# Attention and FFN block on one core: q and k as scaled fp16 pairs, keys kept in SBUF

### What is the reference?

```python
def xattn(x, z, Wq, Wkv, Wo):                      # x: 32x256x256, z: 32x77x128
    Q = (x @ Wq.T).reshape(B, xN, 16, 16)
    KV = (z @ Wkv.T).reshape(B, zN, 2, 16, 16)
    K, V = KV[:, :, 0], KV[:, :, 1]
    attn = softmax(einsum('bqhd,bkhd->bhqk', Q, K) * SCALE)
    O = einsum('bhqk,bkhd->bqhd', attn, V).reshape(B, xN, 256)
    return O @ Wo.T

def ffn(x, Ws1, Ws2, W1, W2, Wr):
    out_shared = square(relu(xf @ Ws1)) @ Ws2      # 256 -> 128 -> 256
    rw = softmax(top_2(xf @ Wr))
    prob = trunc(einsum('tk,tke->te', rw, onehot)) # not zero only where a weight is 1
    out_routed = ...                               # 8 experts, weighted by prob
    return out_shared + out_routed

x = x + xattn(layernorm(x), ctx_512, Wq, Wkv, Wo)
x = x + ffn(layernorm(x), Ws1, Ws2, W1, W2, Wr)
```

### What was edited?

q, k, their stacks and the negated maxima become fp16 (2 bytes), q and k still as a high and a low part. So that they fit fp16, each is divided by a power of two found on the chip: for q from a bound by the columns of `wq` (with a square root on POOL), multiplied into `wq`; for k from a bound by the largest entries of z and `wk`, applied where the keys leave PSUM. The product of both scales goes into the exponentials' scale, and the maxima row carries 2^-15 in `mh` against 2^15 in `kst`. The high and low keys stay in SBUF in `kth` and `ktl`, POOL writes `kbd` from `kth`, and the load of `kT` for each batch is gone. The keys' first part is projected as before but leaves PSUM only after the key scale, which needs all of z; the load of the rest of z moves ahead of the second batch's x, and `wq` ahead of `ident`. `kbd` of the first batch is written one step later on POOL. The value scale is found as before, by the same helper functions.

The diff, cut to its core (tiles and semaphores of the scales, and the dropped `bitcast` calls elsewhere, are left out; `bound_sums` are single columns of `psA` and `M0`):

```diff
@@ -21,6 +21,8 @@
...
 VTOP = 14
+QTOP = KTOP = 13
+MTOP = 15
 PARTS = 3
...
@@ -105,8 +107,8 @@
-    kt_d = nc.dram_tensor("kt_scratch", (2 * P, PARTS, NB * NK), FP32, kind="Internal").ap()
-    qt_d = nc.dram_tensor("qt_scratch", (2, (H + 2) * HD, PARTS, S), FP32, kind="Internal").ap()
+    kt_d = nc.dram_tensor("kt_scratch", (2 * P, PARTS, NB * NK), FP16, kind="Internal").ap()
+    qt_d = nc.dram_tensor("qt_scratch", (2, (H + 2) * HD, PARTS, S), FP16, kind="Internal").ap()
     ctx = ExitStack()
...
@@ -135,13 +137,13 @@
...
         mask = sb("mask", [P, NBLK])
-        k_out = X[:, NT - 40:NT, :].rearrange("p n c -> p (n c)")[:, 0:4 * NB * NK].bitcast(FP32R)
-        kth, ktl = (k_out[:, n * 2 * NB * NK:(n + 1) * 2 * NB * NK].rearrange("p (h c) -> p h c", h=2) for n in range(2))
-        kT = sb("kT", [P, 2, 2, NK])
+        kth = sb("kth", [P, 2, NB * NK], FP16)
+        ktl = sb("ktl", [P, 2, NB * NK], FP16)
         headmask = sb("headmask", [P, 8])
-        kbd = sb("kbd", [P, 2, 2, 8 * NK], FP32R)
-        kst = sb("kst", [P, 2, NSL, P], FP32R)
-        qst = sb("qst", [P, 2, NSL, S], FP32R)
+        kbd = sb("kbd", [P, 2, 2, 8 * NK], FP16)
+        kst = sb("kst", [P, 2, NSL, P], FP16)
+        qst = sb("qst", [P, 2, NSL, S], FP16)
         st1 = sb("st1", [P, 2, 6])
...
@@ -155,22 +157,27 @@
...
         mhalf = sb("mhalf", [P, 2])
+        ones_half = sb("ones_half", [P, 1])
         meanw = sb("meanw", [P, P])
...
         xnT = sb("xnT", [P, 2, S])
-        qh = sb("qh", [P, 2, 2, S], FP32R)
-        ql = sb("ql", [P, 2, 2, S], FP32R)
+        qh = sb("qh", [P, 2, 2, S], FP16)
+        ql = sb("ql", [P, 2, 2, S], FP16)
         nm = sb("nm", [P, 2, H])
-        mh = sb("mh", [H, S], FP32R)
+        mh = sb("mh", [H, S], FP16)
         vf = sb("vf", [P, NBLK, HD])
...
         zmax = sb("zmax", [P, 1])
-        zwide = sb("zwide", [P, P])
-        wmax = sb("wmax", [P, 1])
-        bound = sb("bound", [P, 1])
+        wmax = sb("wmax", [P, 4])
+        bound_of = sb("bound_of", [P, 4])
+        bound = sb("bound", [P, 3])
+        qscale = sb("qscale", [P, 3])
+        kscale = sb("kscale", [P, 2])
+        sscale = sb("sscale", [P, 1])
         vscale = sb("vscale", [P, 2])
...
@@ -270,10 +279,10 @@
...
             load_x0(0)
-            for dst, src in ((ident[:, :], ident_d), (wq[:, :, :], wq_d)):
+            for dst, src in ((wq[:, :, :], wq_d), (ident[:, :], ident_d)):
                 sp.dma_start(dst, src).then_inc(query_consts_in, DMA)
+            sp.dma_start(z[:, z0:NB, :], z_d[:, z0:NB, :]).then_inc(z_rest_in, DMA)
             load_x0(1)
-            sp.dma_start(z[:, z0:NB, :], z_d[:, z0:NB, :]).then_inc(z_rest_in, DMA)
             for dst, src in ((sel[MROW:P, :], sel_d), (mask[:, :], mask_d), (headmask[:, :], headmask_d),
...
@@ -286,37 +295,29 @@
...
                 sp.wait_ge(ktl_ready if n == 2 else kth_ready, 2 * c1)
-                sp.dma_start(dst[:, :, n, :], src[:, :, c0 * KC:c1 * KC].bitcast(FP32)).then_inc(kt_stored, DMA)
+                sp.dma_start(dst[:, :, n, :], src[:, :, c0 * KC:c1 * KC]).then_inc(kt_stored, DMA)
             store_keys(0, 0)
             store_keys(0, 1)
-            sp.wait_ge(kt_stored, 2 * DMA)
             kt_rows = kt_d.rearrange("r n (b k) -> (r n) b k", k=NK).rearrange("(i r) b k -> r i b k", r=HR)
-            kt_high = kt_d[:, 0, :].rearrange("(h p) (b k) -> p h b k", p=P, k=NK)
-            def load_kT(b):
-                sp.dma_start(kT[:, b.par, :, :], kt_high[:, :, bass.ds(b.index(), 1), :].rearrange("p h b k -> p h (b k)")
-                             ).then_inc(kT_in[b.par], DMA)
             def load_kst(b):
...
                     src = kt_rows[:, head:head + 3 * (n - 1) + 1:3, bass.ds(b.index(), 1), k0:k0 + c1 - c0]
-                    sp.dma_start(kst[r:r + HR, b.par, first:first + 2 * (n - 1) + 1:2, c0:c1].bitcast(FP32),
+                    sp.dma_start(kst[r:r + HR, b.par, first:first + 2 * (n - 1) + 1:2, c0:c1],
                                  src.rearrange("r i b k -> r i (b k)")).then_inc(kst_in[b.par], DMA)
...
                 sp.dma_start(qt_d[b.par, 0:H * HD, n, :].rearrange("(h p) q -> p h q", p=P),
-                             part[:, b.par, :, :].bitcast(FP32)).then_inc(qt_stored[b.par], DMA)
+                             part[:, b.par, :, :]).then_inc(qt_stored[b.par], DMA)
             def stack_q(b):
                 src = qt_d[b.par].rearrange("r n q -> (r n) q").rearrange("(i r) q -> r i q", r=3 * HR)
-                sp.dma_start(qst[0:2 * HR, b.par, 0:NSL:2, :].bitcast(FP32), src[0:2 * HR]).then_inc(qst_in[b.par], DMA)
-                sp.dma_start(qst[0:2 * HR, b.par, 1:NSL:2, :].bitcast(FP32), src[HR:3 * HR, 0:5]).then_inc(qst_in[b.par], DMA)
+                sp.dma_start(qst[0:2 * HR, b.par, 0:NSL:2, :], src[0:2 * HR]).then_inc(qst_in[b.par], DMA)
+                sp.dma_start(qst[0:2 * HR, b.par, 1:NSL:2, :], src[HR:3 * HR, 0:5]).then_inc(qst_in[b.par], DMA)
             def step(l, a, m, c, d, f, g):
...
@@ -345,18 +346,13 @@
...
                                  ).then_inc(x_in[nx.par], DMA)
-                if l.exists:
-                    if (l - 2).exists:
-                        sp.wait_ge(kbd_ready, (l - 2).at(2, 2))
-                        stand_alone(sp)
-                    load_kT(l)
                 if isinstance(l.i, int) and l.k == 0:
...
                         sp.dma_start(qt_d[p, H * HD:(H + 1) * HD].rearrange("r n q -> (r n) q"),
-                                     kst[0:HR, p, 0:S // P, :].rearrange("r s c -> r (s c)").bitcast(FP32)).then_inc(pad_stored, DMA)
+                                     kst[0:HR, p, 0:S // P, :].rearrange("r s c -> r (s c)")).then_inc(pad_stored, DMA)
                 if a.exists and (a - 2).exists:
...
@@ -463,17 +460,21 @@
...
             def diagonal_keys(b):
-                pool.wait_ge(kT_in[b.par], b.at2(DMA))
-                stand_alone(pool)
+                if isinstance(b.i, int) and b.k % KB == 0 and b.k <= KB:
+                    pool.wait_ge(kth_ready, 2 if b.k == 0 else 2 * NKC)
                 if (b - 2).exists:
...
                     nc.gpsimd.tensor_tensor(kbd[:, b.par, h, :].rearrange("p (h k) -> p h k", k=NK),
-                                            kT[:, b.par, h, :].unsqueeze(1).to_broadcast([P, 8, NK]),
+                                            kth[:, h, bass.ds(b.index() * NK, NK)].unsqueeze(1).to_broadcast([P, 8, NK]),
                                             headmask[:, :].unsqueeze(2).to_broadcast([P, 8, NK]), ALU.mult).then_inc(kbd_ready, 1)
             def step(l, a, m, c, d, f, g):
+                if isinstance(l.i, int) and l.k == 0:
+                    pool.wait_ge(root_in, 1)
+                    nc.gpsimd.tensor_tensor(qscale[:, 0:1], bound[:, 0:1], ones_half[:, :], ALU.pow).then_inc(root_done, 1)
                 if f.exists:
...
@@ -483,8 +484,11 @@
...
                             nc.gpsimd.tensor_copy(vh[:, p, :, HD:OC], mask[:, :].unsqueeze(2)).then_inc(pool_step, 1)
-                        pool.wait_ge(pool_step, 6)
-                    diagonal_keys(l)
+                        pool.wait_ge(pool_step, 7)
+                    if (l - 1).exists and isinstance(l.i, int) and l.k == 1:
+                        diagonal_keys(l - 1)
+                    if not isinstance(l.i, int) or l.k > 0:
+                        diagonal_keys(l)
                 if m.exists:
...
@@ -513,7 +517,8 @@
...
                         act.wait_ge(kproj, n + 1)
-                        nc.scalar.activation(kth[:, h, c * KC:(c + 1) * KC], key_bank[n % 4][:, 0:KC], ACT.Copy).then_inc(kth_ready, 1)
+                        nc.scalar.activation(kth[:, h, c * KC:(c + 1) * KC], key_bank[n % 4][:, 0:KC], ACT.Identity,
+                                             scale=kscale[:, 0:1]).then_inc(kth_ready, 1)
             def step(l, a, m, c, d, f, g):
...
@@ -525,9 +530,9 @@
...
                         act.wait_ge(pv_done, c.at(6, j - 1))
-                    nc.scalar.activation(ph[:, e, 0:n, :], src, ACT.Exp, scale=SCALE)
-                    nc.scalar.activation(src, src, ACT.Exp, scale=SCALE).then_inc(ph_ready, 1)
+                    nc.scalar.activation(ph[:, e, 0:n, :], src, ACT.Exp, scale=sscale[:, 0:1])
+                    nc.scalar.activation(src, src, ACT.Exp, scale=sscale[:, 0:1]).then_inc(ph_ready, 1)
                 exps(0)
...
@@ -549,15 +554,18 @@
...
                         nc.scalar.activation(kst[MROW:P, p, :, :].rearrange("r s c -> r (s c)"), sel[MROW:P, :],
-                                             ACT.Copy).then_inc(kst_ready, 1)
-                if key_part(a) is not None:
+                                             ACT.Copy, scale=2.0 ** MTOP).then_inc(kst_ready, 1)
+                if isinstance(a.i, int) and a.k == 0:
+                    act.wait_ge(k_scale, 1)
+                    keys(0)
+                if a.exists and key_part(a) is not None:
                     keys(key_part(a))
...
```

(141 more changed lines are left out.)

### What did one profiled run look like?

How to read it: one execution, slowest core, us unless ns; L and a number is a source line. 1 busy time by engine, 2 the same in 40 slices (tenths; PEclk the granted TensorE clock), 3 DMA queues, 4 the chain that set the end, 5 groups by cost and what they waited for, 6 DMA issues and landing times.

```text
span 516.1 us, 14552 instructions
## 1 busy us (share of the span) xinstructions
PE 453.7 (88%) x4300; PEld 387.4 (75%) x4300; DVE 389.0 (75%) x882; ACT 314.0 (61%) x692; POOL 256.9 (50%) x396
## 2 busy tenths in 40 slices
PE   6476789988999999999999999999999999998873
PEld 4354668877888888888888888888888888886752
DVE  5565676877888888878888888888878888877547
ACT  2424555764766676667776766666676667775631
POOL 4441455543666665555555555566665555522320
PEclk9967887998999999999999999999999999998896
DMA  8786999999898898889988889888888988876001
GB/s 232 214 215 148 257 266 273 310 260 235 196 227 208 215 226 210 218 220 229 220 226 208 210 207 231 215 203 221 207 219 204 219 224 224 206 199 140 22 21 42
DMA packets 136340, 106.12 MB, mean 206 GB/s; under 512 B 48240, under 2 KB 134352, under 8 KB 136176
## 3 DMA queue, kind: packets, MB, share of 16 engines
q1 hardware_dynamic: 136304, 105.67, 81.2%
HBM read 58.65 MB, written 41.22 MB: 194 GB/s over the span
## 4 chain that ended last, share of the span: by engine, by line
PE 54%; DVE 15%; issue 12%; DMA 6%; ACT 6%; SPq 2%; DVEq 2%; POOL 1%; POOLq 0%; ACTq 0%
PE M L892 16%; PE M L934 11%; PE psA L876 7%; DVE nm L701 5%; DMA qst<-mh 5%; PE psS L837 5%; PE psO L858 4%; PE M L883 3%; DVE ost L736 3%; DVE pl L690 2%; PE M L998 2%; ACT hr L574 2%; DVE on L726 2%; PE psA L970 2%; DVE rden L721 1%
## 5 line engine op out<-in xcount | busy, mean ns | idle before, releaser
L690 DVE TENSOR_TENSOR pl<-psS,ph 128x512 f16<-128x512 f32 x192 | 122.7, 639 | 37.6 <-ACT psS L530 37.6
L701 DVE TENSOR_REDUCE nm<-psA 128x8 f32<-128x616 f32 x128 | 101.9, 796 | 33.5 <-PE psA L876 33.5
L528 ACT ACTIVATE ph<-psS 128x512 f16<-128x512 f32 x192 | 106.3, 554 | 30.4 <-PE psS L837 29.2
L530 ACT ACTIVATE psS<-psS 128x512 f32<-128x512 f32 x192 | 107.2, 558 | 0.0
L837 PE MATMUL psS<-qst,kst 128*128 128x256 f32 x352 | 96.8, 351 | 5.8 <-DMA qst<-mh 5.1
L421 POOL TENSOR_SCALAR ve<-mv 128x2 f32<-128x2 f32 x32 | 6.1, 191 | 153.4 <-DVE mv L715 153.3
L858 PE MATMUL psO<-vh,ph 128*128 128x34 f16 (+1 forms) x704 | 75.3, 181 | 7.3 <-DVE pl L690 7.2
L876 PE MATMUL psA<-kbd,qh 128*128 128x308 f32 x256 | 68.6, 351 | 13.2 <-DVE nm L701 12.2
L472 POOL TENSOR_TENSOR kbd<-kT,headmask 128x616 fp32r<-128x616 f32 x64 | 76.8, 1221 | 4.0 <-DMA kT<-kt_scratch 4.0
L858 PEld LDWEIGHTS psO<-vh,ph 128*128 128x128 f16 x704 | 57.6, 96 | 22.5 <-DVE pl L690 7.8
L858 PE MATMUL psO<-vh,pl 128*128 128x34 f16 (+1 forms) x704 | 73.1, 178 | 0.0
(11 more groups left out here) (99 smaller groups left out, 825.2 us busy)
## 6 DMA issues: line engine op xcount, KB each, us to landing
qst<-qt_scratch SPq DMA_DIRECT2D x32, 576.0 KB, 5.1
qt_scratch<-qh SPq DMA_DIRECT2D x64, 256.0 KB, 2.4
qst<-qt_scratch SPq DMA_DIRECT2D x32, 480.0 KB, 6.7
X<-in_x SPq DMA_DIRECT2D x32, 256.0 KB, 6.4
qt_scratch<-ql SPq DMA_DIRECT2D x32, 256.0 KB, 2.5
out<-ost SPq DMA_DIRECT2D x32, 256.0 KB, 4.9
qst<-mh SPq DMA_DIRECT2D x32, 176.0 KB, 3.7
kt_scratch<-X SPq DMA_DIRECT2D x3, 1232.0 KB, 9.2
```

Of the source, the lines that this page charges most:

```text
L528: nc.scalar.activation(ph[:, e, 0:n, :], src, ACT.Exp, scale=SCALE)
L530: nc.scalar.activation(src, src, ACT.Exp, scale=SCALE).then_inc(ph_ready, 1)
L690: nc.vector.tensor_tensor(pl[:, e, 0:n, :], psS[e][:, 0:n * S].rearrange("p (n q) -> p n q", n=n), ph[:, e, 0:n, :], ALU.subtract).then_in ...
L701: nc.vector.tensor_reduce(nm[:, t, 8 * h:8 * h + 8].rearrange("p (g h) -> p g h", g=2), src, AX.X, ALU.max, negate=True).then_inc(max_read ...
```

### What were the times without the change?

| | before |
|---|---|
| median of 3 runs | 517.97 us (517.12 to 519.02) |
| the profiled execution, its own time | 518.02 us |
| span of its profile | 516.1 us |
| busy in the span: PE, DVE, ACT, POOL | 88%, 75%, 61%, 50% |
| mean granted TensorE clock, share of full speed | 0.954 |
| moved by DMA | 106.12 MB, 136340 packets |
| DMA packets under 512 B, under 2 KB | 48240, 134352 |

### What was predicted before the run?

It took the early steps as bound by waits for the q stack's transfer and the steady stretch by PE, busy 95%. Terms -7.5 (start), -7 (steady stretch on) and +2 (head) sum to -12.5 us: 505.5 us, range 494 to 514.

### What happened to the run time?

New time over old: 0.9763, so faster.

The changed kernel took 505.48 us (median of 4 runs, 505.3 to 507.45), beside 518.35 us for the kernel before (517.12 to 519.02, 4 runs). The ratio is 0.9763 with a 95% interval of 0.9732 to 0.9794. The profiled span went from 516.1 to 503.4 us.

The account below looks back on a forecast made before the run.

Parts of the forecast that it names:

- the early steps: Start, until about 130 us: scores wait for the q stack with its maxima row; halved bytes save 7.5 us.
- the steady stretch: 23 batches in 310 us, PE busy 95%: shorter weight loads save 0.25 us a batch, 7 us over 28 batches.
- the head: Before the first stored key: key scale and chains of tiny steps come in, key-load round trip goes; 2 us more.
- two exposed places: Steady stretch: weight loads of 97 ns for 190 ns save about 0.1 us in each; the places aren't named.
- the flow: Steady stretch, outside the exposed places: shorter weight loads save 0.05 us a batch.
- the second place: Steady stretch: the other of two exposed places where a shorter weight load saves about 0.1 us; not named.
- The rival that the scales would put 12 us in front of the first scores: Head: engines queue behind scale chains, early steps bound by PE and DVE order; 526 us; slower given 0.05.

Follow-up runs that it names:

- the runs on the cause: The six follow-up experiments, one changing the kernel before and five changing the changed kernel; measured 502.67 to 515.58 us.

### Why was the prediction right?

The forecast was 505.5 us in a range of 494 to 514, as the sum of three places: 7.5 us less in the early steps, 7 us less from the steady stretch on, 2 us more at the head. The time was 505.48 us beside 518.35 for the kernel before, a ratio of 0.9763 (0.9732 to 0.9794). That the sum met the time so closely is luck: by the traces the three terms were 9.9 us less, 5.1 us less and 2.4 us more, and the errors cancelled. (Each is read from one execution; executions with the same head differ there by about 1 us, and the five early steps took 65.97 to 66.93 us in four kernels with the changed kernel's traffic.)

**The main cause is traffic in the early steps.** The kernel before moved 106.12 MB, the changed one 63.20 MB. Between the third and the eighth batch's projection the DMA engines were 96% busy, in four of the five steps PE waited for the transfer of the maxima row that completes the stack of q, and the five steps took 74.85 us. They take 66.20 us now, at 63% DMA share: 8.65 us less, two thirds of all. With 39.1 of the 42.9 MB put back into the changed kernel, every fp16 product kept, they took 74.45 us, the DMA share was 95%, and the time was 515.58 us, 0.9975 of the kernel before (0.9943 to 1.0007). With only the transfers of q halved in the kernel before, all its products in their old formats, they took 67.36 us.

**The early term had the right mechanism and was 2.4 us short.** The prediction named the wait for that transfer, from pieces of 3.84 and 5.57 us on the chain of waits, took 2 us off each transfer, and put 1.5 us on each of three steps and 1 us on each of the next three. The maxima row's transfers of the five steps took 4.05, 4.63, 3.73, 5.57 and 6.01 us before and 2.62 to 2.64 us after: 2.2 us less on average, so the 2 us were right. The first of the six steps gave 1.3 us, ahead of the third mark, and the other five 1.3, 1.7, 1.3, 1.3 and 3.0. The miss is the last one, forecast at 1 us: it took 16.54 us, with the transfer of 6.01 us in it, and fell to the steady length. (The steady step of the kernel before is 13.69 us, not 13.5 as the prediction had it.)

**The effect of bytes isn't additive.** Halving the bytes of q alone in the kernel before gained 7.5 us in the five steps, while giving the changed kernel the old bytes of q alone cost only 3.4 us. In the latter run the maxima row took 4.68 us at 100.2 us and was not on the chain of waits, so a step has some slack before a late transfer costs anything; where that slack ends was not measured. Whoever had run only one of the two would have put the share of the q stacks at 87% or at 39%.

**The steady stretch was the term that was sized too high**: forecast 0.25 us a step and 7 us, measured 0.18 us a step (13.69 to 13.51), 4.2 us over 24 steps and 0.9 us behind them, the latter within the 56.9 to 59.8 us that the end took in the runs on the cause. The prediction said that a shorter weight load (190 to 97 ns) would save 0.1 us in each of two exposed places and 0.05 us in the flow. One place was exposed: the pair of products for the row maxima that stands behind a wait fell from 0.55 to 0.44 us. The step that failed is the second place, which the prediction didn't name. The other pair that got 0.11 us shorter, 0.38 to 0.27 us in the flow, was not exposed: it lies between the transposes of y and the first FFN product, and these are 0.69 us apart in both kernels, because ACT's copy of the transposed y, 0.60 us long, runs between them and the product starts 0.05 us after its end. So PE now idles for that copy once a batch (7.7 us in 23 batches, none before), and the gain is nothing. The flow gave somewhat more than 0.05 us (scores, values and the third pair of the maxima, each 0.01 to 0.03 shorter). With the maxima's products put back to fp32r the steady step took 13.65 us: about three quarters of the gain are theirs. The traffic has no part in the steady step: it stayed at 13.69 us with less traffic in the kernel before, and at 13.51 us with 102.33 MB in the changed kernel.

The Trainium skill, page "TensorE: Matmul & The Clock Gate", section "Weight-path perf modes — Fast Weight Load (FWL) and DoubleRow", says that the fast weight load comes on by itself for 128 weights of a type that isn't FP32, and was measured at about 2x. The trace agrees for fp16, 97 ns against 190 ns for the fp32 weights of the FFN product. It doesn't show a faster load for fp32r, which took 190 ns as well.

**The head** was forecast at 2 us more. The first copy of the normalised x came 4.3 us later (14.03 us for 9.71), and the copy of the first maxima row 2.4 us later (44.19 us for 41.83), which is the whole head before the first early wait. The chain for the scale of q stands ahead of the first norm, because POOL takes the root before it in the program's order; with constants in place of both scales the third copy of the normalised x came 3.7 us earlier. Some was won back on the way: the reduction over z, 2.71 us on the chain of waits before, is off it, and the three pairs for the maxima there took 0.69 to 0.71 us each for 0.88 to 0.90. The rival that the scales would put 12 us in front of the first scores named the right chain with nearly three times its length.

**What the prediction didn't see**: ACT was busy for 30.5 us more in all, and 28.7 of them were the exponentials, which take their scale from a tile now. It happened to cost little: with an immediate number there the time was 504.0 us, ratio 0.9749 (0.9698 to 0.9799), not told apart from the changed kernel's, and the usual steady step was 13.51 us with either. Nor did it see that PE's granted clock falls where it waits for slow transfers. The granted clock over the five steps was 0.90 before and 0.98 after, 0.96 with the bytes of q halved in the kernel before, 0.92 with them as before in the changed one, and 0.88 with nearly all traffic back. With that traffic PE idled 3.6 us more in the early steps than in the changed kernel, and its same products were busy for 4.4 us more.

**What stays open**: the split of the 8.65 us of the two kernels themselves. PE was busy for 5.5 us less and idle for 3.5 us less in that stretch, but its products changed format too, so the clock's share can't be read from them.

### What carries over to other kernels?

Look for the transfers that stand on the chain of waits, and at the DMA share by stretch: an average of 81% hid 96% over five steps, where fewer bytes paid off, while the steady stretch at 89% had no transfer on its chain and gained nothing from them. To test a share of traffic, take it out of one kernel and put it back into the other: if the two don't agree, the effect isn't additive, and neither number is the share. And where a product gets shorter, look at what runs beside it: here a copy on ACT between two products of PE set their distance, and one of two gains of 0.11 us went into waiting for it.

### What the hardware did that was not expected

The type of an activation's scale operand has a price. Exponentials of 128x512 by form, ACT from 130 to 440 us, first in the changed kernel (scale from a tile), then in the kernel before (immediate):

```profile
L533 ACT ACTIVATE ph<-psS,sscale 128x512 f16<-128x512 f32 x114 | 77.5, 680 | 7.6 <-PE psS L905 7.4
L535 ACT ACTIVATE psS<-psS,sscale 128x512 f32<-128x512 f32 x114 | 74.3, 652 | 0.0
```

```profile
L530 ACT ACTIVATE psS<-psS 128x512 f32<-128x512 f32 x113 | 67.0, 593 | 0.0
L528 ACT ACTIVATE ph<-psS 128x512 f16<-128x512 f32 x112 | 65.9, 588 | 11.6 <-PE psS L837 10.8
```

The first exponential of each pair (`ph`, 680 ns for 588) is 92 ns longer and the second (`psS`, 652 ns for 593) 59 ns. With the scale as an immediate number in the changed kernel they took 588 and 593 ns again. The Trainium skill, page "ScalarE: Activation LUTs", section "What ACT_TABLE_LOAD costs", gives about 93 ns for each such operand; the first exponential agrees with 92 ns, and the second, issued right behind it, shows less with 59 ns.
